# A graph network layer: be added to x ahead of the gathers, seven TensorE-gathered tiles a turn, dst sums on two column halves

**Profile.** How to read it: one execution, slowest core, us unless ns; L and a number is a source line. 1 busy time by engine, 2 the same in 40 slices (tenths; PEclk the granted TensorE clock), 3 DMA queues, 4 the chain that set the end, 5 groups by cost and what they waited for, 6 DMA issues and landing times.

```text
span 3581.0 us, 58693 instructions
## 1 busy us (share of the span) xinstructions
PE 3385.5 (95%) x18863; PEld 2674.9 (75%) x18863; DVE 1954.6 (55%) x2645; ACT 341.8 (10%) x526; POOL 2686.3 (75%) x2837
## 2 busy tenths in 40 slices
PE   4799999999999999999999999999999999999996
PEld 2577777777777777777777777777777777777775
DVE  4456556556556556556556556556556556555554
ACT  2001001001001001001001011001001011010000
POOL 7777777777777777777777777777777777777775
PEclk6799999999999999999999999999999999999997
DMA  6222222222222222222222222222222222222221
GB/s 160 47 50 52 50 49 55 49 49 54 49 50 54 49 49 55 49 52 51 50 51 51 49 51 53 49 51 52 50 51 52 49 53 51 49 51 52 50 52 38
DMA packets 271512, 190.60 MB, mean 53 GB/s; under 512 B 118238, under 2 KB 223716, under 8 KB 271226
## 3 DMA queue, kind: packets, MB, share of 16 engines
q0 software_dynamic: 90656, 93.01, 14.9%
q1 hardware_dynamic: 174088, 84.05, 8.6%
q10 hardware_dynamic: 6738, 13.16, 1.3%
HBM read 186.55 MB, written 3.41 MB: 53 GB/s over the span
## 4 chain that ended last, share of the span: by engine, by line
POOL 43%; DMA 35%; issue 19%; DVE 1%; SPq 1%; PE 1%; POOLq 1%; ACT 0%; DVEq 0%; ACTq 0%
POOL rows L223 43%; DMA rows<-x_rows,index 21%; DMA index<-src_groups 13%; SPq L515 1%; PE win L282 0%; DVE msg L273 0%; POOLq L221 0%; DVE x_parts L430 0%; ACT msg L289 0%; ACT x_parts L425 0%; DVE hT L836 0%; POOLq L220 0%; PE ps_node L324 0%; POOLq L599 0%; DMA x_class<-x_classes 0%
## 5 line engine op out<-in xcount | busy, mean ns | idle before, releaser
L223 POOL DMA_INDIRECT rows<-x_rows,index x2833 | 2686.1, 948 | 867.3 <-issue 839.1
L491 PE MATMUL far_x<-x_parts,far_hot 128*128 128x512 f32 x10140 | 2446.4, 397 | 0.0
L491 PEld LDWEIGHTS far_x<-x_parts,far_hot 128*128 128x128 f32 x10140 | 1903.8, 188 | 405.5 <-issue 8.5
L273 DVE TENSOR_TENSOR msg<-pre,rows 128x512 f32<-128x512 f32 x403 | 278.4, 691 | 1189.6 <-issue 807.8
L480 DVE TENSOR_TENSOR far_hot<-far_key,dve_const 128x1664 fp32r<-128x1664 int32 x390 | 732.2, 1877 | 0.0
L282 PEld LDWEIGHTS win<-onehot,msg 128*64 128x64 f32 x6448 | 416.0, 140 | 314.9 <-issue 249.4
L282 PE MATMUL win<-onehot,msg 128*64 128x64 f32 x6448 | 465.2, 227 | 154.8 <-issue 80.5
L289 ACT ACTIVATE msg<-msg 128x512 f32<-128x512 f32 x403 | 254.3, 631 | 2828.0 <-DVE msg L273 2825.7
L261 PE MATMUL pre<-We_diag,edge 128*128 128x256 f32 x1612 | 455.7, 406 | 8.3 <-DMA edge<-edge_groups 3.5
L500 DVE TENSOR_TENSOR far_picked<-far_x,far_mask 128x512 f32<-128x512 f32 x390 | 269.9, 692 | 324.1 <-PE far_x L491 324.1
L261 PEld LDWEIGHTS pre<-We_diag,edge 128*128 128x128 f32 x1612 | 289.6, 194 | 110.4 <-DMA edge<-edge_groups 81.6
(11 more groups left out here) (63 smaller groups left out, 212.7 us busy)
## 6 DMA issues: line engine op xcount, KB each, us to landing
edge<-edge_groups SPq DMA_DIRECT2D x403, 128.0 KB
rows<-x_rows,index POOLq DMA_INDIRECT x2833
far_key<-far_keys SPq DMA_DIRECT2D x390, 64.0 KB, 2.9
index<-src_groups SPq DMA_DIRECT2D x403, 4.0 KB
x_class<-x_classes ACTq DMA_DIRECT2D x13, 256.0 KB, 2.7
hT<-x_T ACTq DMA_DIRECT2D x2, 1568.0 KB, 14.9
xc<-x_chunks ACTq DMA_DIRECT2D x14, 224.0 KB
out<-y ACTq DMA_DIRECT2D x14, 224.0 KB, 2.0
```

What stands on the lines that cost most here:

```text
L223: pool.indirect_dma_start(out=rows[:, s, t * D:(t + 1) * D], out_offset=None, in_=x, in_offset=bass.IndirectOffsetOnAxis(ap=index[:, s, t: ...
L273: nc.vector.tensor_tensor(msg[:, s, :], pre[:, s, :], rows[:, s, :], ALU.add).then_inc(rows_added, 1)
L491: mm = nc.tensor.matmul(far_x[:], far_hot[:, q % 2, k, :], x_parts[:, part, k * CX:(k + 1) * CX], start=(k == 0 and part == 0), stop=(k == ...
```

**Starting point.**

| | before |
|---|---|
| median of the timed runs | 3583.4 us |
| the profiled execution: its own time | 3582.75 us |
| the profiled execution: its span in the trace | 3581.0 us |
| TensorE matmul busy | 3385.5 us (95%) |
| TensorE weight load busy | 2674.9 us (75%) |
| GpSimd busy | 2686.3 us (75%), 2833 gathers of 948 ns |
| VectorE busy | 1954.6 us (55%) |
| ScalarE busy | 341.8 us (10%) |
| granted TensorE clock, mean | 0.981 |
| chain that ended last | GpSimd 43%, DMA 35%, issue 19% |

**Computes.**

```python
msg  = relu(x[src] + edge_attr @ We + be)            # 412,500 edges, 64 features
aggr = segment_sum(msg, dst, num_segments=12500)     # dst is sorted
h = (1 + eps_gin) * x + aggr
h = relu(h @ W1 + b1) @ W2 + b2
h = where(h >= 0, h, 0.2 * h)
h = layernorm(h) * gamma + beta
out = layernorm(x + h)
```

**Modification.**

- be is added to x on the chip in the first two turns: a copy of x with be in it is written to device memory in five parts, and later turns gather from it; the classes in SBUF get be as well. The bf16 matmul of be is gone from the third turn on.
- The last class has only two blocks of nodes, so its two parts stand side by side in one matmul of 256 columns: 25 matmuls for a gathered tile, not 26. The masks repeat those two blocks.
- In each turn the sixth group has two tiles gathered by TensorE instead of one: 7 a turn, and 41 indirect DMAs a turn, not 42. There are three buffers for the gather's one-hot matrices.
- The dst sums of even tiles go to PSUM partitions 0 to 63 and those of odd tiles to 64 to 127; hT has 128 partitions, its upper half is cleared at the start, and W1 is stacked twice, so that the hidden layer adds the two halves.
- On TensorE the edge products of the group three ahead now come before the dst sums; the load of edge features is issued one group earlier.

```diff
-TABLES = -(-NFAR // P)
-TABLE_ROWS = [min(P, NFAR - j * P) for j in range(TABLES)]
-assert P * CB == CLASS and CLASS & (CLASS - 1) == 0 and TURN % 2 == 0 and FAR_FROM % 2 == 0
-assert TAIL_TILES == TG - 1 and FAR_TURN == 2 and TABLES == 4
+DOUBLE = 5
+FAR_ITEMS = [(q, TG - 1) for q in range(DOUBLE)] + [(DOUBLE, TG - 2), (DOUBLE, TG - 1)]
+PER_TURN = len(FAR_ITEMS)
+HOT_BUFFER = [0, 1, 0, 1, 0, 1, 2]
+HOT_BUFFERS = 3
+NEAR_TILES = [TG - sum(of == q for of, _ in FAR_ITEMS) for q in range(TURN)]
+NDOUBLE = TURNS - FAR_TURN
+FULL = NCLASSES - 1
+LAST_BLOCKS = -(-(N - FULL * CLASS) // P)
+LAST = 2 * LAST_BLOCKS
+TABLES = [(FAR_FROM + j * P, 1, min(P, NFAR - j * P), TG - 1, j * P) for j in range(-(-NFAR // P))]
+TABLES += [(FAR_FROM + DOUBLE, TURN, NDOUBLE, TG - 2, NFAR)]
...
+        x_parts = sb("x_parts", [P, 2, FULL * CX], F32R)
+        x_last = sb("x_last", [P, LAST * D], F32R)
...
-        def gather_group(pool, s, nth, tiles=TG):
+        def gather_group(pool, s, nth, tiles=TG, of=x):
...
-                    out=rows[:, s, t * D:(t + 1) * D], out_offset=None, in_=x,
+                    out=rows[:, s, t * D:(t + 1) * D], out_offset=None, in_=of,
...
-        def pe_sums(pe, turn, q):
+        def is_double(turn, q):
+            return q == DOUBLE and has_far(turn, q)
+
+        def pe_sums(pe, turn, q, be_in_rows):
 
             s = q % SLOTS
             pe.wait_ge(rows_added, TURN * turn + q + 1)
-            nc.tensor.matmul(pre[:, s, :], ones_b[:], be_group[:], start=True, stop=False)
+            if not be_in_rows:
+                nc.tensor.matmul(pre[:, s, :], ones_b[:], be_group[:], start=True, stop=False)
             pe.wait_ge(edge_loaded[s], 16 * filled(turn, q))
             for h in range(HALVES):
                 w = QUARTERS * D
                 mm = nc.tensor.matmul(pre[:, s, h * w:(h + 1) * w], edge[:, s, h * P:(h + 1) * P], We_diag[:],
-                                      start=False, stop=(h == HALVES - 1))
+                                      start=be_in_rows, stop=(be_in_rows or h == HALVES - 1))
             mm.then_inc(pre_ready, 1)
...
-                mm = nc.tensor.matmul(win[0:D, 0:WIN], msg[:, s, t * D:(t + 1) * D], onehot[:, s, t, :],
-                                      start=(t == 0), stop=(t == TG - 1))
+                half, nth = t % 2, t // 2
+                mm = nc.tensor.matmul(win[half * D:(half + 1) * D, 0:WIN], msg[:, s, t * D:(t + 1) * D],
+                                      onehot[:, s, t, :], start=(nth == 0), stop=(nth == TG // 2 - 1))
             mm.then_inc(win_ready, 1)
...
-            nc.vector.tensor_tensor(to, win[0:D, 0:WIN], to, ALU.add).then_inc(added, 1)
+            nc.vector.tensor_tensor(to, win[:, 0:WIN], to, ALU.add).then_inc(added, 1)
...
+        def sp_load_raw(sp, i):
+
+            if i >= 2:
+                sp.wait_ge(x_be_stored[i % 2], 16 * (i // 2))
+            sp.dma_start(xb_part[i % 2], x_raw_parts[i]).then_inc(raw_loaded[i % 2], 16)
+
+        def dve_add_be(dve, i):
+
+            dve.wait_ge(raw_loaded[i % 2], 16 * (i // 2 + 1))
+            part = xb_part[i % 2].rearrange("p (r f) -> p r f", f=D)
+            nc.vector.tensor_tensor(part, part, be_all[0:XB_P].unsqueeze(1).to_broadcast((XB_P, XB_ROWS, D)),
+                                    ALU.add).then_inc(be_added, 1)
+
+        def sp_store_x_be(sp, i):
+
+            sp.wait_ge(be_added, i + 1)
+            sp.dma_start(x_be_parts[i], xb_part[i % 2]).then_inc(x_be_stored[i % 2], 16)
...
+        def dve_class_add(dve, k):
+
+            dve.wait_ge(class_loaded[k % 2], 16 * (k // 2 + 1))
+            whole = class_blocks(x_class[:, k % 2, :], CB)
+            nc.vector.tensor_tensor(whole, whole, be_all[:].unsqueeze(2).to_broadcast((P, D, CB)),
+                                    ALU.add).then_inc(class_added, 1)
...
-        def pe_far(pe, turn, q):
-
-            i = far_index(turn, q)
+        def pe_far(pe, turn, q, t):
+
+            i = far_index(turn, q, t)
+            buffer = HOT_BUFFER[FAR_ITEMS.index((q, t))]
             pe.wait_ge(far_hot_ready, i + 2)
             pe.wait_ge(far_masked, i + 1)
-            for k in range(NCLASSES):
+            for k in range(FULL):
                 for part in range(2):
-                    mm = nc.tensor.matmul(far_x[:], far_hot[:, q % 2, k, :], x_parts[:, part, k * CX:(k + 1) * CX],
-                                          start=(k == 0 and part == 0), stop=(k == NCLASSES - 1 and part == 1))
-            mm.then_inc(far_summed, 1)
-
-        def dve_far_pick(dve, turn, q):
-
-            i = far_index(turn, q)
+                    nc.tensor.matmul(far_x[:], far_hot[:, buffer, k, :], x_parts[:, part, k * CX:(k + 1) * CX],
+                                     start=(k == 0 and part == 0), stop=False)
+            nc.tensor.matmul(class_blocks(far_x[:], CB)[:, :, 0:LAST], far_hot[:, buffer, FULL, :], x_last[:],
+                             start=False, stop=True).then_inc(far_summed, 1)
...
+        def sp_edge(sp, turn, q):
+
+            g, s = TURN * turn + q, q % SLOTS
+            sp.wait_ge(pre_ready, g + 1)
+            sp.dma_start(edge[:, s, :], edges[bass.ds(g, 1)].rearrange("a p e -> (a p) e")).then_inc(edge_loaded[s], 16)
+
+        def sp_index(sp, turn, q, far):
+
...
-            gather_group(pool, q % SLOTS, filled(turn, q), TG - 1 if far else TG)
+            gather_group(pool, q % SLOTS, filled(turn, q), NEAR_TILES[q] if far else TG, x_be if far else x)
...
+                    for i in range(2):
+                        pool.wait_ge(x_be_stored[i], 16 * len(range(i, XB_PARTS, 2)))
...
+                    if not (last_turn(turn) and q + SLOTS > TURN):
+                        turn_s, _ = at(turn, q, SLOTS)
+                        pe_sums(pe, turn, q + SLOTS, not isinstance(turn_s, int) or turn_s >= FAR_TURN)
+                    if is_double(*at(turn, q, 2)):
+                        pe_far(pe, *at(turn, q, 2), TG - 2)
                     pe_window(pe, turn, q)
-                    if not (last_turn(turn) and q + SLOTS > TURN):
-                        pe_sums(pe, turn, q + SLOTS)
                     if hidden_of is not None:
                         pe_hidden(pe, hidden_of, turn * TURN)
                     if output_of is not None:
                         pe_output(pe, output_of)
                     if has_far(*at(turn, q, 2)):
-                        pe_far(pe, *at(turn, q, 2))
+                        pe_far(pe, *at(turn, q, 2), TG - 1)
...
-                nc.vector.memset(hT[:, NPAD:NPAD + WIN], 0.0)
+                nc.vector.memset(hT[0:D, NPAD:NPAD + WIN], 0.0)
+                nc.vector.memset(hT[D:P, :], 0.0)
...
-                        dve_far_pick(dve, *at(turn, q, 1))
+                        dve_far_pick(dve, *at(turn, q, 1), TG - 1)
+                    double = not last and is_double(*at(turn, q, 2))
+                    if double:
+                        dve_far_hot(dve, *at(turn, q, 2), TG - 1)
+                        dve_far_pick(dve, *at(turn, q, 2), TG - 2)
+                        dve_add(dve, turn, q)
                     if not last and has_far(*at(turn, q, 3)):
-                        dve_far_hot(dve, *at(turn, q, 3))
-                    dve_add(dve, turn, q)
+                        first = TG - 2 if is_double(*at(turn, q, 3)) else TG - 1
+                        dve_far_hot(dve, *at(turn, q, 3), first)
+                    if not double:
+                        dve_add(dve, turn, q)
...
+                        first, after = CLASSES_AT[q]
+                        for k in range(first, after):
+                            dve_class_add(dve, k)
+                            if k > first:
+                                dve_rest(dve, k - 1)
+                        dve_rest(dve, after - 1)
+                        if q >= 1:
+                            dve_add_be(dve, q - 1)
...
```

More of the change, by code:

```diff
@@ L65 @@
 PIECE = CX
-TABLES = -(-NFAR // P)
-TABLE_ROWS = [min(P, NFAR - j * P) for j in range(TABLES)]
-assert P * CB == CLASS and CLASS & (CLASS - 1) == 0 and TURN % 2 == 0 and FAR_FROM % 2 == 0
-assert TAIL_TILES == TG - 1 and FAR_TURN == 2 and TABLES == 4
+DOUBLE = 5
[10 more added lines that the diff above has]
+TABLES += [(FAR_FROM + DOUBLE, TURN, NDOUBLE, TG - 2, NFAR)]
+NFAR_ALL = NFAR + NDOUBLE
+assert P * CB == CLASS and CLASS & (CLASS - 1) == 0 and LAST <= CB and NDOUBLE <= P and NFAR_ALL <= 512
+assert PER_TURN == TURN + 1 and DOUBLE == TURN - 1 and TAIL_TILES == NEAR_TILES[0] == TG - 1
+assert FAR_TURN == 2 and len(TABLES) == 5
 CLASSES_AT = [(0, 2), (2, 4), (4, 6), (6, 8), (8, 10), (10, NCLASSES)]
+XB_PARTS = 5
+XB_P = 125
+XB_ROWS = N // (XB_P * XB_PARTS)
+assert XB_P * XB_PARTS * XB_ROWS == N and XB_PARTS == TURN - 1
 WIN = 64
@@ L240, in gathers @@
             before = 16 * TG * 2 * FAR_TURN
-            return before + 16 * (TG - 1) * (2 * (turn - FAR_TURN) + q // SLOTS + 1)
+            in_slot = NEAR_TILES[q % SLOTS::SLOTS]
```

(119 more changed lines are left out.)

84 lines of the change are left out of this document (46 added, 38 removed).

**Predicted.** The prediction took GpSimd's gathers, one every 1.25 us, as the bound: 3583.4 - 81 (gathers removed) + 8 (setup) = 3510 us, and a little TensorE limitation made it 3514 us, between 3502 and 3560.

**After the run.** Change in run time: -1.1%.

| | before | after |
|---|---|---|
| median of the timed runs | 3583.3 us | 3542.6 us |
| ratio, with its 95% interval | | 0.9885 [0.9874, 0.9897] |
| span of the profiled execution | 3581.0 us | 3540.1 us |
| GpSimd gathers | 2833 | 2768 |
| first gather of the third turn starts at | 132.1 us | 165.9 us |

With a fourth run the median before is 3583.3 us. The change is 40.7 us faster. The spans and the last two rows say where the time went. The stretch of the 65 later turns (and the seven gathers of the last group), from the first gather of the third turn to the last gather, became 72.2 us shorter (3420.9 to 3348.7). It began 33.7 us later. What comes after the last gather took 25.6 us instead of 28.0. Together that is -40.9 us, the difference of the spans.

What follows compares the result with a forecast made beforehand.

Steps and rivals of the forecast that it cites:

- GpSimd bounds: GpSimd's gathers, one every 1.25 us, set the time; one of 42 fewer in each of 65 turns saves 81 us.
- TensorE keeps up: TensorE's turn: if matmuls on both column halves overlap, dst sums fall towards 0.55 us and the turn to 49.6 us.
- If the halves gained nothing: TensorE's turn with dst sums still 1.05 us: upper bound 52.6 us, 51.5 as likely, against 51.25 for 41 gathers.
- The way to be slower: Column halves gain nothing and two gather products stall TensorE: 53.0 us a turn, 3624 us; slower by over 0.2%: chance 0.06.
- The other half of that way to be slower: On TensorE, two gather products in a row stall it for the pick between them; no separate size given.
- The setup gives back 5 to 10 us: VectorE's first-turn clearing of hT, thirteen class adds and five adds for x's copy stall 5 to 10 us.

**Why the prediction was right, and which term it mis-sized.**

The prediction was 3514 us, between 3502 and 3560, faster with a chance of 0.9. Measured were 3542.6 us. The direction and the mechanism were right; the gain was 40.7 us where 69 were forecast.

In what follows a turn is six groups of eight tiles, the later turns are the 65 from the third on, and the dst sums are the one-hot matmuls that add up the messages by dst.

The main cause of the measured outcome: GpSimd's indirect DMAs, one every 1.25 us, are the bound, and the change takes one of 42 out of each of 65 turns. With six TensorE-gathered tiles a turn put back, and all else of the change kept, the kernel took 3616.2 us, and its later turns 3420.4 us, against 3420.9 before the change and 3348.7 with it. Of that gain 34 us went back at the start, to the copy of x that the change makes for be: without the copy the kernel took 3507.2 us.

Point by point:

- GpSimd bounds, and 65 x 1.25 = 81 us lie on the path. Right. Its longest wait after the second turn is 0.3 us, before and after. The stretch shortened by 72.2 us, not 81; the rest is in the last point but one below.
- TensorE keeps up, if the two column halves overlap; the turn then takes 49.6 us. Right, and shown to be needed: the 16 dst matmuls went from 1.12 to 0.69 us, a turn takes 49.6 us against 51.2 for the gathers, and with all sums on one half the kernel took 3654.2 us, 53.0 us a turn. That the turn came out at the very figure is in part luck: the parts missed and cancelled. A group's dst sums take 0.62 us until the next product starts, where 0.55 were forecast, its edge products 0.95 for 0.83, and a gather product 5.69 for 5.90; the stall of the next point is in the measured turn too. The Trainium skill, "TensorEngine Tiling (Array Packing)", section "Key Properties", says that different tiles of the array can load weights and multiply in parallel. The trace agrees: the 16 weight loads shrank from 1.01 to 0.55 us.
- If the halves gained nothing, a turn would take at most 52.6 us, and 51.5 was called as likely. Both were too low. With all sums on one half the groups alone make 52.3 us; the dense layers, which neither figure had, add 3.1 us in one turn of five. They cost nothing while TensorE has slack and their full length once it has none. The way to be slower, at 53.0 us a turn, was priced at 3624 us; the run with 53.0 us a turn took 3654.2 us, since its third turn also started 39 us later than before the change (171.3 against 132.1) where the price had 8 for it.
- The other half of that way to be slower, a stall between the two gather products in a row: the stall is there, 0.39 us a turn, and fits into the slack.
- The setup gives back 5 to 10 us. This is the term that was mis-sized: the third turn starts 33.7 us later. The prediction counted VectorE's new work, which delays nothing: with the copy of x left out, but the clearing of hT and all class adds kept, the third turn starts at 131.0 us, earlier than before the change (132.1). What it did not price were the copy's ten transfers of 625 KB, the six on the chain of work 7.2 to 9.2 us each, chained through two buffers and standing in the SP queue in front of index loads. Four buffers instead of two changed nothing (3544.4 us), since a store and a load issued together moved no faster than one after the other and took 15.6 us. Issuing each transfer as 112 and 13 partitions instead of 125 brought 20.9 us (3521.7 us), with the same bytes and buffers.
- Nothing was set down for the pace of the gathers. It changed a little: gathers that came over 0.04 us late sum to 13.5 us of excess in the later turns after, and 4.8 before, which is the 9 us missing above. In the kernel after, all of them lie in the turns in which VectorE does the norms, five to a chunk. That there are norms is not enough: the kernel with six TensorE-gathered tiles a turn does the same norms, and its late gathers sum to 1.4 us. What differs is which gathers meet them. Between 250 and 3480 us the kernel after has 57 gathers longer than 0.98 us, and each starts while one of VectorE's elementwise norm operations (L405 to L428) runs; 69 gathers start so in all. With six tiles it is 12 gathers, 10 of them long.
- Nothing was set down for the end either. The time behind the last gather fell from 28.0 to 25.6 us. Of that 0.8 us are the last dst sums, 1.94 us on one half and 1.12 on two, both at a granted clock of 0.50; 1.5 us are the last 14 matmuls of the second dense layer, 3.25 us at a granted clock of 0.50 before and 1.77 us at 1.00 after.

The part on be, taken by itself, does not pay in this form. Leaving be on TensorE and making no copy took 3534.9 us (3533.5 to 3535.7 in four runs), 7.7 us less than the change (3542.0 to 3544.3). Relief from the be matmul is worth 27.7 us (3534.9 to 3507.2), the copy costs 35.4; with the transfers in two it would cost 14.5.

Open: why a gather that starts during such an operation takes longer. That it does is read from the timelines; no run moved the norms.

**What to carry to other kernels.**

- When one engine's instruction count sets the pace, price a change by how many of those instructions it removes, and then check for the second engine that it stays under the new pace in every turn, the rare ones with extra work included: here 1.6 us of slack a turn absorbed the dense layers (3.1 us in one turn of five), 0.2 us did not.
- New setup work is priced by its transfers and by what queues behind them, not by the engine time of its adds. Look at how many DMA engines a transfer keeps busy: a transfer of 125 partitions took 7.2 us here, and the same bytes as 112 and 13 partitions 4.9 us. More buffers do not help where the rate is what is short.

**What the runs showed of the hardware that was not expected.**

- A DMA of 125 partitions and 625 KB took 7.2 us (load) or 8.9 us (store), with 0.31 of the DMA engines busy while it moved alone; as 112 and 13 partitions, 4.9 and 5.1 us, with all engines busy in the last 3.3 us of the load.
- Of the dst sums' matmuls, fp32 with 64 columns, 16 on alternating column halves take 0.69 us, against 1.12 on one half (both at a granted clock of 1.00).
- GpSimd's gather of 0.94 us takes up to 1.3 us where it starts while one of VectorE's elementwise norm operations runs, as in this stretch of the timeline of the kernel after. With six TensorE-gathered tiles a turn, where only 12 gathers start so instead of 69, the late ones sum to 1.4 us and not 13.5:

```profile
1660.46 0.62 DVE L422 TENSOR_TENSOR y<-y,gamma_sb 128x448 f32<-128x448 f32 x1
...
1660.72 1.18 POOL L248 DMA_INDIRECT rows<-x_be,index  x1 [0.31 <-issue]
1661.11 0.63 DVE L424 TENSOR_TENSOR y<-y,beta_sb 128x448 f32<-128x448 f32 x1
```
